# Scatter-adds spread over two tables of sums in place of four, in a four-layer graph network kernel

## The edit

`TABLES` becomes 2. Chunk `j` of a step goes to table `j % 2`, so that each table takes two scatter-adds in a step (`ROUNDS`). A scatter-add still waits for the one before it on its table: that is now two scatter-adds back in place of four. The loops that zero, load and add up the tables go over two.

```diff
-TABLES = BATCH
+TABLES = 2
+ROUNDS = BATCH // TABLES
...
             for j in range(TABLES):
-                sp.wait_ge(scattered[j], 16 * STEPS)
+                sp.wait_ge(scattered[j], 16 * ROUNDS * STEPS)
...
                     for j in range(BATCH):
-                        pool.wait_ge(scattered[j], t * 16)
+                        pool.wait_ge(scattered[j % TABLES], t * (16 * ROUNDS) + 16 * (j // TABLES))
                         pool.sem_inc(gate["pool"], 1)
                         pool.indirect_dma_start(
-                            sums_d[j],
+                            sums_d[j % TABLES],
                             bass.IndirectOffsetOnAxis(ap=RX[q][:, j:j + 1].bitcast(u32), axis=0),
                             R[q][:, j, :], None, compute_op=ALU.add,
-                        ).then_inc(scattered[j], 16)
+                        ).then_inc(scattered[j % TABLES], 16)
```

## The computation

```python
def _L3_gnn_ref(x, W, edge_src, edge_dst, edge_val):
    msgs = edge_val[:, None] * x[edge_dst]
    h1 = jax.ops.segment_sum(msgs, edge_src, num_segments=n)
    degree = jax.ops.segment_sum(edge_val, edge_src, num_segments=n)
    h1 = h1 / (degree[:, None] + 1e-06)
    h = jnp.concatenate([x, h1], axis=1)
    return h @ W
...
x = _layernorm(x + _L3_gnn_ref(x, L3_gnn_W, src, dst, edge_weight), axis=-1)
```

## Baseline

| | us |
|---|---|
| median of 3 runs | 6575.63 |
| lowest to highest | 6557.19 to 6586.67 |
| the profiled execution, own time | 6567.52 |
| its span in the trace | 6565.7 |
| GpSimd busy in the span | 4564.4 (70%) |
| scatter-adds (L508), GpSimd busy | 1286.1 in 832 instructions |

### Its profile

One profiled execution on the slowest core, in us unless ns is written; L12 is line 12 of the kernel. 1 busy time (PEld: TensorE's weight loads), 2 busy tenths in 40 slices (PEclk: granted clock), 3 DMA queues, 4 the chain that ended last, 5 costly groups with the idle time before them and its releaser, 6 DMA issues.

```text
span 6565.7 us, 88472 instructions
## 1 busy us (share of the span) xinstructions
PE 3980.5 (61%) x20216; PEld 3215.1 (49%) x20268; DVE 2719.4 (41%) x6958; ACT 1023.1 (16%) x3215; POOL 4564.4 (70%) x4229
## 2 busy tenths in 40 slices
PE   4555555433333345555555888888876666666663
PEld 3444444333333333333335888888654454554553
DVE  4444444233333345555555555555551111111115
ACT  2222222100000000000002111111232222222222
POOL 7777776277777747777773777777228888888882
PEclk8777777565655565655557999999875555555556
DMA  3111111321111112211213555555115555555554
GB/s 84 49 50 50 50 50 44 110 52 52 52 52 52 52 54 53 53 53 52 53 51 96 153 148 152 151 151 150 46 37 71 72 72 72 72 71 71 71 68 106
DMA packets 567519, 491.81 MB, mean 75 GB/s; under 512 B 107259, under 2 KB 492795, under 8 KB 567492
## 3 DMA queue, kind: packets, MB, share of 16 engines
q0 software_dynamic: 226304, 273.32, 22.4%
q1 hardware_dynamic: 329044, 201.77, 11.1%
q10 hardware_dynamic: 12144, 16.42, 0.8%
HBM read 402.90 MB, written 88.22 MB: 75 GB/s over the span
## 4 chain that ended last, share of the span: by engine, by line
DMA 24%; POOL 21%; PE 19%; issue 15%; DVE 2%; ACTq 0%; ACT 0%; SPq 0%; POOLq 0%; DVEq 0%
POOL space L445 14%; DMA sums<-R,RX 13%; DMA space<-table,IX 7%; POOL sums L508 7%; PE ps L1168 6%; DMA space<-table_p,IX 2%; PE ps L1240 2%; PE ps L1241 2%; PE ps L1250 2%; PE ps L1259 2%; PE ps L1239 2%; DMA space<-sums 1%; PE ps L1227 1%; DVE acc L1096 1%; ACTq L616 0%
## 5 line engine op out<-in xcount | busy, mean ns | idle before, releaser
L445 POOL DMA_INDIRECT space<-table,IX x1664 | 1569.9, 943 | 628.7 <-issue 531.8
L1168 PE MATMUL ps<-space 128*128 128x128 f32 x4992 | 1146.0, 423 | 1367.7 <-DMA space<-table,IX 885.0
L1168 PEld LDWEIGHTS ps<-space 128*128 128x128 f32 x4992 | 1064.8, 324 | 1476.1 <-ACT space L548 513.0
L508 POOL DMA_INDIRECT sums<-R,RX x832 | 1286.1, 1546 | 274.9 <-issue 135.6
L821 DVE TENSOR_TENSOR acc<-acc,ps 128x128 f32 x2496 | 716.7, 287 | 1334.0 <-PE ps L1168 1174.9
L445 POOL DMA_INDIRECT space<-in_x,IX x832 | 832.6, 1001 | 281.4 <-issue 281.1
L445 POOL DMA_INDIRECT space<-table_p,IX x832 | 785.1, 944 | 319.0 <-issue 262.7
L1339 PE MATMUL ps<-Mw,ET 128*128 128x129 f32 x1664 | 426.4, 437 | 493.8 <-ACT R L715 493.8
L1339 PEld LDWEIGHTS ps<-Mw,ET 128*128 128x128 f32 x1664 | 371.2, 328 | 548.1 <-issue 548.1
L1083 DVE TENSOR_TENSOR ET<-ps,srcF 128x512 f32<-128x512 f32 x208 | 143.9, 692 | 1180.5 <-PE ps L1339 1180.5
L526 ACT COPY IX<-srcI 128x8 int32 (+1 forms) x424 | 82.3, 195 | 2925.9 <-DMA space<-table,IX 2066.3
(11 more groups left out here) (153 smaller groups left out, 5583.3 us busy)
## 6 DMA issues: line engine op xcount, KB each, us to landing
space<-in_edge_attr_t SPq DMA_DIRECT2D x104, 512.0 KB
space<-table_q SPq DMA_DIRECT2D x832, 64.0 KB
space<-table_x SPq DMA_DIRECT2D x832, 64.0 KB
space<-table,IX POOLq DMA_INDIRECT x1664, 2.5
space<-in_x,IX POOLq DMA_INDIRECT x832
space<-table_p,IX POOLq DMA_INDIRECT x832
sums<-R,RX POOLq DMA_INDIRECT x832, 3.3
sums<-zeros ACTq DMA_DIRECT2D x40, 322.5 KB, 5.8
```

Of the source, the lines that this page charges most:

```text
L445: pool.indirect_dma_start(G[b][:, j, :], None, table, bass.IndirectOffsetOnAxis(ap=IX[b][:, j:j + 1].bitcast(u32), axis=0),).then_inc(gath ...
L508: pool.indirect_dma_start(sums_d[j], bass.IndirectOffsetOnAxis(ap=RX[q][:, j:j + 1].bitcast(u32), axis=0), R[q][:, j, :], None, compute_op ...
L1168: last = mm(bank(2 * b, 2)[:, j * P:(j + 1) * P], rows[:, j, :], O[b][:, j, :], start=True, stop=True)
```

## A guess before measuring

It took GpSimd to bound the scatter stage before, and the loop of start, landing and hand-over after. 6576 us plus 200 for the loop, minus 51 for zeroing and the end, gave 6725 us, range 6650 to 6790.

## On the chip

Slower: a run takes 2.4% more time than it did.

The kernel after takes 6724.67 us (median of 4 runs, 6721.06 to 6735.62). The kernel before, with one run more beside it, takes 6567.49 us (6557.19 to 6586.67). The ratio is 1.0239, with a 95% interval of 1.0209 to 1.0268: slower by 157 us.

The account below looks back on a forecast made before the run.

Parts of the forecast that it names:

- The loop: Scatter stage: start, landing and hand-over take 4.18 us for two scatter-adds, 2.09 us each in place of 1.85, 200 us more.
- What bounds the stage before: Scatter stage before the change: GpSimd bound, a start every 1.85 us, no landing waited for, sequencer some 4.1 us ahead.
- The rival: Scatter stage: hand-over hidden behind the scatter-add between, 0.40 us suffices, pace stays, 6525 us; faster by over 0.5%: chance 0.10.
- Zeroing: Zeroing of the tables, which the next layer waits for: 20 of 40 issues of 0.81 us go, saving 16 us.
- The end: After the scatter-adds: seven 6.28 us reductions halve, 22 us; loads save about 2 us a group; some 35 us.
- the base: Whole kernel before the change: the 6576 us from which the prediction's sum starts.

## Review

### Why the prediction held, and where a term of it was off

The main cause of the slowdown is the wait for the scatter-add before on the same table. With two tables it is two scatter-adds back in place of four. The loop from a scatter-add's start to its landing, and from there through the hand-over to the start of the one that waits for it, is 4.21 us, and no longer fits into the 3.70 us that two scatter-adds take GpSimd. The stage of 832 scatter-adds went from 1537.8 to 1749.8 us. With four tables kept and only the wait moved to two back, the kernel took 1.036 and 1.034 times as long in two comparisons, with none of the change's savings. With the scatter-adds going to two tables, and four still zeroed and added up, it took 6792.90 us, beside 6793.65 us for the second of these. With four tables and the wait three back it took 0.9999 times as long.

The prediction forecast 6725 us and slower; the kernel took 6724.67 us. Point by point:

- **What bounds the stage before.** It said: GpSimd's own 1.85 us a scatter-add, with no landing waited for, since the sequencer is 4.1 us ahead. This held: with the wait three back the lead was only 2.1 us and the pace was still 1.85 us.
- **The loop.** It said 3.3 us to the landing, 0.02 us, and 0.86 us from the semaphore instruction to a start on an idle engine, 4.18 us, so 2.09 us a scatter-add and 200 us more. With four tables and the wait moved to one back the loop shows alone, 4.21 us (the kernel took 8536.61 us, one run), and the stage after grew by 212 us. The two parts were off by a little, in opposite directions. In the stage after, a landing came 3.35 us after its start on average, later than the median of 3.3 us that the sum used. The hand-over, from the landing to the start, was 0.79 us at the median and 0.86 us on average, against 0.88 us in the sum, which had read it at one start only, the first of the stage. The trace puts 1.54 us of the 3.3 us into the instruction and 1.8 us behind it. The Trainium skill ("Perfetto Trace Analysis", Per-instruction lifecycle) says that such an instruction's reported end is when the last descriptor is written, not when the data has moved; the trace agrees, with landings 1.8 us behind that end.
- **The rival.** It said that the hand-over might hide behind the scatter-add between, so that 0.40 us would do. Only about a third of the starts follow at the old gap of 0.30 us or near it (at most 0.35 us); the mean gap is 0.56 us. None started sooner than 0.79 us after the landing that it waited for, and with the 3.35 us to the landing that is over the 3.70 us of two scatter-adds.
- **Zeroing.** It said 16 us; the stretch fell from 33.1 to 16.6 us.
- **The end: the term that was mis-sized.** It said about 35 us: 22 us from halved reductions and 2 us a group from the loads. The reductions fell by more than half, from 6.28 to 2.03 us, 30 us in seven; yet the end became only 24.7 us shorter. Load and reduction left the chain, and a path that they had covered took over: each group's output tile is made, normalised and stored before the next one may use it, 11.5 to 12.6 us a round, where the round before was 14.7 to 15.2 us. The prediction counted the savings of load and reduction in full, as if nothing else bounded the end. With the savings alone (scatter-adds and waits as before, two of the four tables neither zeroed, loaded nor added up) the end was 24.0 us shorter, and the whole kernel 0.56% faster.
- **How the sum came out so near.** Its terms missed by +12 us (the loop) and +10 us (the end); the base was 6576 us, where the further run gave 6567 us; and the dense part ahead of the stage ran 13 us shorter at a higher granted clock (0.88 against 0.80) in the profiled execution. These offset one another, so that the forecast came within 1 us is luck. The direction is not: it rests on the loop, forecast at 4.18 us and measured at 4.21 us.

What stays open: the scatter stage after the change was 22 to 31 us shorter than in three runs with the same distance of the wait (four tables and the wait two back, twice, and the scatter-adds alone on two tables). Against the two of these whose traces have every landing, the 22 to 23 us are accounted for by the landings: 3.35 us after the start on average in place of 3.41 us, at a hand-over of 0.86 us in all three. Why they came sooner no run tells; the runs were not timed beside the change. The change (1.0239) is also some 0.4% better than its two halves together (1.0341 x 0.9944 = 1.0283), which is about the same difference.

### What to carry to other kernels

In these runs a chain of scatter-adds that each wait for an earlier one cost nothing as long as start, landing and hand-over, divided by the number of places back, stayed under the issue pace: 4.21 us over four or three was free at 1.85 us, over two it was not. Before taking buffers or tables away, work out that quotient from the landing times and the hand-over from the wait to a start on an idle engine, which does not show while the engine is busy. By this test three tables would keep the pace here; only their wait, three back on four tables, was run.

### What the runs showed of the hardware

- VectorE's reduction of two values for each of 903 outputs in each partition took 2.03 us, of four values 6.28 us: half the input in a third of the time (1.13 against 1.74 ns an element of a partition). Why was not tried.
- From a landing to the start of the scatter-add that waits for it, on an idle GpSimd, it is 0.79 us at the least and at the median, against 0.30 us between two that follow each other without a wait. A sequencer with a lead of 2.1 us hid it as well as one with 4.1 us.
- From the end of the instruction, a scatter-add of 128 rows (64.5 KB) lands 1.8 us later. The Trainium skill ("DMA: Bandwidth & Descriptors", Anatomy of one DMA) puts the fixed cost of a DMA issued from GpSimd, setup included, at about 2.0 us, most of it the confirmation of the last write. The 1.8 us behind the instruction are of that size, but from start to landing it was 3.3 us here, with the 1.54 us in which the instruction runs; no run tells what the 1.8 us consist of.
